# The last slot of a ViT tower works by feature halves, in banks of their own

## The edit

In slot 17 the gates' second feature halves go to banks of their own (two of s1, one of s2), the state's products run first for all three gates' first half (SA_0) and then for the second (SA_1), and gates and state update follow by halves. The output product (CU) runs by feature half, its two token halves in two banks, and the bias and the first image's addition are done by token half. X of the last image comes after CU, and ScalarE copies it behind the fourth tanh. The core of the diff:

```diff
 LAST_ORDER = (0, 8, 1, 9, 2, 10, 3, 11, 4, 12, 5, 13, 14, 15, 6, 7)
+X_COPY_BEHIND = 4
 ADDED_ORDER = [image for image in LAST_ORDER if image >= ACCUMULATED]
...
     S2_6.16 S2_7.16 PV_1.16 S2_8.16 S2_9.16 X.15 S2_10.16 S2_11.16 XT2.16 PV_2.16 PV_3.16 F.16 I.16 IC.16
-    FC.16 WO.17 G.16 GC.16 X.16 XT2.17 F.17 I.17 G.17 IC.17 FC.17 GC.17 X.17""".split()
+    FC.16 WO.17 G.16 GC.16 X.16 XT2.17 F.17 I.17 G.17 SA_0.17 SA_1.17 CU.17 X.17""".split()
 ACT_FIRST = """XT1.0 Q.0 K.0 Q2.0 K2.0 Q3.0 KP_1.0 K3.0 KP_2.0 LN1.0 EXP3.0 V.0 XT1.1 Q.1 K.1 Q2.1 K2.1 KP_1.1 K3.1 Q3.1
...
     E_4.16 E_5.16 E_6.16 E_7.16 HALF_0.16 E_8.16 E_9.16 LN2.16 E_10.16 E_11.16 XT2.16 CHI.15 HALF_1.16 X.15
-    F.16 I.16 LN2.17 G.16 XT2.17 X.16 CHI.16 F.17 I.17 G.17 X.17""".split()
+    F.16 I.16 LN2.17 G.16 XT2.17 X.16 CHI.16 GATES_0.17 GATES_1.17""".split()
 DVE_FIRST = """XT1.0 STATS1.0 DOTS_0.0 DOTS_1.0 DOTS_2.0 DOTS_3.0 DOTS_4.0 USC.1 SHIFT1.0 LOGITS.0 M_0.0 M_1.0 XT1.1 M_2.0
...
 STATE_APART = SLOTS - 3
+FINAL = SLOTS - 1
 FIRST_BODIES, LAST_BODY = 4, 15
...
         c_ready = sem("c_ready")
-        cu_ready = sem("cu_ready")
+        rest_full, rest_gates = sem("rest_full"), sem("rest_gates")
+        cu_full, cu_ready = sem("cu_full"), sem("cu_ready")
         pre_ready, tanh_ready, summed = sem("pre_ready"), sem("tanh_ready"), sem("summed")
...
             return stage[:, JOB_BANK[job], :]
+
+        def gate_half(job, m):
+
+            other = {"F": s1[:, 0], "I": s1[:, 1], "G": s2[:, 1]}
+            return other[job][:, 0:S] if m else bank(job)[:, 0:S]
+
+        def cu_half(i):
+
+            return (stage[:, 1], s2[:, 0])[i][:, 0:D]
         def residual(slot, back):
...
             split_state_hi(START)
+
+            def store_x(slot):
+
+                full(act, slot, "X")
+                act.copy(xo[:, bass.ds(slot.at(lambda t: (t - 2) * IMG), IMG)], bank("X"))\
+                   .then_inc(stage_emptied[JOB_BANK["X"]], 1)
             for name, n, slot in steps("ACT"):
...
                     last.then_inc(stage_emptied[JOB_BANK[name]], 1)
+                elif name == "GATES":
+                    for g, job in enumerate("FIG"):
+                        if n == 0:
+                            full(act, slot, job)
+                            wait(act, c_ready, slot, lambda t: t - 1)
+                        else:
+                            act.wait_ge(rest_full, g + 1)
+                        done = rest_gates if n else stage_emptied[JOB_BANK[job]]
+                        act.activation(gate[:, g, n, :], gate_half(job, n), ACT.Tanh, scale=0.5 if job in "FI" else 1.0,
+                                       bias=gate_b[:, g, n:n + 1]).then_inc(done, 1)
                 elif name == "X" and slot.back:
-                    full(act, slot, "X")
-                    act.copy(xo[:, bass.ds(slot.at(lambda t: (t - 2) * IMG), IMG)], bank("X"))\
-                       .then_inc(stage_emptied[JOB_BANK["X"]], 1)
+                    store_x(slot)
                 elif name == "MT" and slot.middle:
...
             for n, k in enumerate(LAST_ORDER):
+                if n == X_COPY_BEHIND:
+                    store_x(Slot(FINAL))
                 at = slice(k * IMG, (k + 1) * IMG)
...
             split_state_lo(START)
+            def state_half(slot, m):
+
+                f, i, g, c = gate[:, 0, m, :], gate[:, 1, m, :], gate[:, 2, m, :], c2[:, m, :]
+                if m == 0:
+                    emptied(dve, slot, "F")
+                else:
+                    dve.wait_ge(rest_gates, 1)
+                dve.scalar_tensor_tensor(out=f, in0=f, scalar=1.0, in1=c, op0=ALU.add, op1=ALU.mult)
+                if m == 0:
+                    emptied(dve, slot, "I")
+                    emptied(dve, slot, "G")
+                else:
+                    dve.wait_ge(rest_gates, 3)
+                dve.scalar_tensor_tensor(out=i, in0=i, scalar=1.0, in1=g, op0=ALU.add, op1=ALU.mult).then_inc(c_half, 1)
+                dve.wait_ge(c_half, slot.t + m)
+                dve.scalar_tensor_tensor(out=c, in0=f, scalar=0.5, in1=i, op0=ALU.mult, op1=ALU.add).then_inc(c_ready, 1)
+
             for name, n, slot in steps("DVE"):
...
                     c = c2[:, :, :].rearrange("p m t -> p (m t)")
-                    if n == 0:
+                    if slot.t == FINAL:
+                        state_half(slot, n)
+                    elif n == 0:
                         emptied(dve, slot, "F")
...
                            .then_inc(attn_ready, 1)
-            dve.wait_ge(stage_full[1], job_number(1) + 1)
-            dve.tensor_tensor(cu[:, :, :], stage[:, 1, :].rearrange("p (i c) -> p i c", i=TILES),
-                              bo_row[:, :].unsqueeze(1).to_broadcast([P, TILES, D]), ALU.add).then_inc(cu_ready, 1)
-            dve.wait_ge(cu_ready, 1)
-            dve.wait_ge(stage_emptied[1], job_number(1))
+            def finish_cu(i):
+
+                dve.wait_ge(cu_full, i + 1)
+                dve.tensor_tensor(cu[:, i, :], cu_half(i), bo_row[:, :], ALU.add).then_inc(cu_ready, 1)
+                dve.wait_ge(cu_ready, i + 1)
+
             flat_cu = cu[:, :, :].rearrange("p i c -> p (i c)")
-
-            dve.wait_ge(stage_emptied[JOB_BANK["X"]], job_number(JOB_BANK["X"]))
+            finish_cu(0)
+            wait(dve, stage_emptied[JOB_BANK["X"]], Slot(FINAL - 1), lambda t: jobs_before(t, "X") + 1)
             dve.wait_ge(reloaded, 16 * (RING - ACCUMULATED))
...
                 at = slice(k * IMG, (k + 1) * IMG)
-                dve.tensor_tensor(xo[:, at], xo[:, at], flat_cu, ALU.add).then_inc(pre_ready, 1)
+                if k == IMAGES - 1:
+                    emptied(dve, Slot(FINAL), "X")
+                if n == 0:
+                    early, late = (slice(k * IMG + i * D, k * IMG + (i + 1) * D) for i in range(2))
+                    dve.tensor_tensor(xo[:, early], xo[:, early], cu[:, 0, :], ALU.add)
+                    finish_cu(1)
+                    dve.tensor_tensor(xo[:, late], xo[:, late], cu[:, 1, :], ALU.add).then_inc(pre_ready, 1)
+                else:
+                    dve.tensor_tensor(xo[:, at], xo[:, at], flat_cu, ALU.add).then_inc(pre_ready, 1)
                 if n >= 2:
...
                         by_feature(job, WF + g, xt2, UF + g).then_inc(stage_full[JOB_BANK[job]], 1)
+                    elif slot.t == FINAL:
+                        if job == "F":
+                            pe.wait_ge(s1_emptied, S1_BANKS * IMAGES)
+                            pe.wait_ge(probs_ready, S2_BANKS * IMAGES)
+                        for m in range(2):
+                            product(gate_half(job, m), split_terms(split_weight(WF + g), xt2, slice(m * P, (m + 1) * P), EVERY))
                     else:
...
                         times_v(slot, n)
+                elif name == "SA":
+                    wait(pe, c_lo_ready, slot, lambda t: t - 1)
+                    for g, job in enumerate("FIG"):
+                        terms = split_terms(split_weight(UF + g), c_split, slice(n * P, (n + 1) * P), EVERY)
+                        product(gate_half(job, n), terms, False)\
+                            .then_inc(rest_full if n else stage_full[JOB_BANK[job]], 1)
+                elif name == "CU":
+
+                    pe.wait_ge(stage_emptied[1], job_number(1))
+                    for k in range(KT):
+                        pe.wait_ge(c_ready, IMAGES + 1 + k)
+                        for i in range(TILES):
+                            last = pe.matmul(cu_half(i), c2[:, k, i * P:(i + 1) * P], w_all[:, UX, k, :], start=(k == 0),
+                                             stop=(k == KT - 1), skip_group_check=True)
+                            if k == KT - 1:
+                                last.then_inc(cu_full, 1)
                 elif name in ("FC", "IC", "GC"):
...
-            pe.wait_ge(stage_emptied[1], job_number(1))
-            pe.wait_ge(c_ready, IMAGES + 1)
-            by_token(1, whole_terms(c2, UX))
 def _lay_out(inputs):
```

## The program it belongs to

```python
def step(c, xt):
    ft = sigmoid(xt @ wf.T + c @ uf.T + bf)
    it = sigmoid(xt @ wi.T + c @ ui.T + bi)
    gt = tanh(xt @ wc.T + c @ uc.T + bc)
    return ft * c + it * gt, None
c_final, _ = lax.scan(step, c0, x)                      # x = layernorm(h)
y = tanh(einsum('tbi,oi->tbo', x, wo) + c_final @ uo.T + bo)
h = h + y
```

## The kernel as it stood

| | |
|---|---|
| median of three runs | 571.9 us |
| the profiled execution | 570.23 us, its span 568.5 us |
| TensorE busy | 481.3 us (85%) |
| VectorE busy | 435.0 us (77%) |
| ScalarE busy | 313.5 us (55%) |
| DMA, mean over the span | 81 GB/s |
| VectorE in 550 to 560 us | 10.00 us busy of 10 |
| DMA in 550 to 555 and 555 to 560 us | 134 and 244 GB/s |

### One profiled run, no edit

The page is one execution under the profiler, slowest core; times in us unless marked ns, Lnnn a source line. Parts: engine busy times, 40 slices in busy tenths (PEclk is TensorE's granted clock), DMA queues, the critical chain, the costliest instruction groups (busy, mean ns, idle before and its releaser), DMA issues.

```text
span 568.5 us, 12423 instructions
## 1 busy us (share of the span) xinstructions
PE 481.3 (85%) x4472; PEld 400.6 (70%) x4472; DVE 435.0 (77%) x1582; ACT 313.5 (55%) x659; POOL 287.6 (51%) x484
## 2 busy tenths in 40 slices
PE   0068787999899999999999999999999999999840
PEld 0056556878788888787787878787878787787830
DVE  6756689777988798878888797879887767865366
ACT  0432365474656656574756564666647465656253
POOL 7354579756365626654584646563664040432022
PEclk9997699999999999999999999999999999999985
DMA  7442413061405240251308050524032222110029
GB/s 273 166 120 60 105 54 88 2 167 38 133 2 127 80 114 21 72 135 40 93 3 204 2 131 2 131 58 113 2 85 67 62 52 81 34 40 1 1 38 258
DMA packets 46989, 46.28 MB, mean 81 GB/s; under 512 B 5328, under 2 KB 45392, under 8 KB 46672
## 3 DMA queue, kind: packets, MB, share of 16 engines
q1 hardware_dynamic: 37808, 37.37, 24.2%
q10 hardware_dynamic: 7488, 6.56, 4.6%
q0 software_dynamic: 1632, 1.57, 1.9%
HBM read 9.56 MB, written 6.29 MB: 28 GB/s over the span
## 4 chain that ended last, share of the span: by engine, by line
PE 60%; DVE 20%; ACT 5%; POOL 5%; issue 5%; DMA 2%; SPq 1%; DVEq 0%; ACTq 0%
PE stage L1021 38%; PE s L1132 6%; PE pv L1177 6%; PE s L1158 4%; PE s L1129 3%; PE stage L1015 2%; POOL ln L537 2%; ACT xn L550 2%; DVE row_max L928 2%; DVE xo L986 2%; DVE hidden L882 2%; PE stage L1004 1%; DVE row_sum L954 1%; DVE neg_max_parts L873 1%; DMA tok_x<-x_in 1%
## 5 line engine op out<-in xcount | busy, mean ns | idle before, releaser
L699 POOL TENSOR_SCALAR_AFFINE_SELECT probs<-probs 128x256 f32<-128x256 f32 (+1 forms) x192 | 100.0, 530 | 149.4 <-ACT probs L813 147.0
L813 ACT ACTIVATE probs<-s 128x512 f32<-128x512 f32 x192 | 107.6, 598 | 26.3 <-PE s L1158 24.6
L928 DVE TENSOR_REDUCE row_max<-s 128x2 f32<-128x512 f32 x128 | 83.9, 685 | 39.7 <-PE s L1132 39.5
L1021 PE MATMUL stage<-xt_hi,w_hi 128*128 128x256 f32 x320 | 99.1, 310 | 4.4 <-DVE xt_lo L910 3.5
L1021 PE MATMUL stage<-xt_hi,w_lo 128*128 128x256 f32 x320 | 92.0, 288 | 0.0
L1021 PE MATMUL stage<-xt_lo,w_hi 128*128 128x256 f32 x320 | 91.8, 287 | 0.0
L783 ACT ACTIVATE gate<-stage,gate_b 128x256 f32<-128x256 f32 x96 | 40.0, 472 | 78.3 <-PE stage L1021 78.3
L1132 PE MATMUL s<-k_stack,q_stack 96*128 96x256 bf16 (+1 forms) x512 | 75.1, 254 | 7.7 <-DMA q_stack<-q_parts 3.1
L936 DVE CUSTOM_DVE_ANT_0 s<-s,mask_qk 128x128 f32<-128x128 f32 x256 | 65.6, 321 | 6.7 <-issue 6.7
L1021 PEld LDWEIGHTS stage<-xt_hi,w_hi 128*128 128x128 f32 x320 | 63.0, 197 | 8.7 <-issue 5.3
L1158 PE MATMUL s<-q_stack,k_stack 98*128 98x256 bf16 (+1 forms) x512 | 66.2, 251 | 1.3 <-ACT probs L813 1.0
(11 more groups left out here) (130 smaller groups left out, 1156.3 us busy)
## 6 DMA issues: line engine op xcount, KB each, us to landing
q_stack<-q_parts SPq DMA_DIRECT2D x96, 128.0 KB, 3.2
k_stack<-k_parts SPq DMA_DIRECT2D x48, 128.0 KB, 3.2
k_stack<-k_parts ACTq DMA_DIRECT2D x48, 128.0 KB, 3.2
tok_x<-x_in SPq DMA_DIRECT2D x8, 512.0 KB, 3.5
hidden<-tok_x SPq DMA_DIRECT2D x60, 64.0 KB, 2.1
out<-xo SPq DMA_DIRECT2D x10, 256.0 KB, 5.0
out<-hidden SPq DMA_DIRECT2D x8, 256.0 KB, 3.0
xo<-weights_in SPq DMA_DIRECT2D x1, 1792.0 KB, 13.5
```

The costliest lines, as they stand in the source:

```text
L699: pool.affine_select(out=own_keys, in_=own_keys, compare_op=ALU.is_ge, fill=0.0, base=0, pattern=[[0, heads], [1, P]], channel_multiplier= ...
L813: act.activation(probs[:, n % PROB_RING, :], s2[:, n % 2, :], ACT.Exp, scale=SCALE)\
L928: dve.tensor_reduce(row_max[:, 1, 2 * n - 8:2 * n - 6], s1[:, n % S1_RING, :].rearrange("p (h k) -> p h k", h=2), AX_X, ALU.max)\
L1021: last = pe.matmul(dst, lhs, rhs, start=(clear and n == 0), stop=(n == len(terms) - 1), skip_group_check=not clear)
```

## A guess before measuring

One chain without slack, 5.93 us from last state product to first finished addition, was to shrink to 3.2 to 3.7 us. Of the 2.2 to 2.7 us gain, 2.5 came off 571.9, giving 569.4 us, between 568.3 and 571.2.

## Measured

New time over old: 0.9967, so close to no change.

The kernel takes 569.15 us (median of 16 runs, 566.73 to 572.36) against 571.92 us before (16 runs, 568.99 to 574.5). The medians lie 2.8 us apart; the ratio is 0.9967 with a 95% interval of 0.9951 to 0.9983: about 1.9 us faster, between 1.0 and 2.8.

A forecast was written before the change was run, and what follows sets the result against it.

The forecast's parts named there:

- TensorE's 72 gate products keep their length, and the first feature half passes beside the second: Last slot: the gate products still end near 542.2 us, and the first feature half passes while TensorE works on the second.
- What remains: From the last state product to the first finished addition: 5.93 us shrink to 3.2 to 3.7 us.
- The half gate: After the last state product only one half gate remains, 0.39 us, taken as 2.31 / 6.
- The first token half of the product: Part of the output product that needs the second feature half; its first token half was put at 0.50 us.
- The two bias additions and two first additions: Behind the output product, done by halves, together 1.3 to 1.6 us.
- The two half updates: State update of the second feature half on VectorE: 0.35 us each if they halve, at most 0.43 us.
- the hops: Passing from engine to engine in the last chain: about 0.1 us to VectorE and 0.14 us to TensorE.
- The 5.93 us: Before the change, from the last state product at 542.20 us to the first finished addition, put at 548.13 us.
- The gain arrives whole at the end: Additions and first stores start earlier and the whole train moves, despite busy transfers in the last 8.5 us; 2.5 us off.
- The feared way out: Moved product and copy delay ScalarE's fifth tanh by more than 2.5 us, ending near 573 us; slower by over 0.5%: 0.05.

## Afterwards

### Why the prediction was right, and where its terms were off

The time was forecast as 569.4 us, 2.5 us less than before, and came out at 569.15 us. The direction and the mechanism held; the gain was forecast somewhat too large, as the ratio of the runs stands for 1.9 us (1.0 to 2.8) and the shortened stretch for 2.09 us. That the two times lie only 0.25 us apart is luck in part: 16 runs of the kernel before spread over 5.5 us, and a second series of 17 runs of it had a median of 570.56 us in place of 571.92.

- **The main cause** is that the last slot's chain, from the last state product to the first tanh, shrank from 6.02 to 3.93 us, so that the additions and the stores behind it start 2.09 us earlier. With the gates, the state and the output product whole again the stretch was 5.49 us, with the output product alone whole 4.49 us. So gates and state by feature half bring 1.00 us, the early half of the output product 0.56 us, and the output product's two token halves, followed by bias and first addition by halves, 0.53 us. These shares hold for building the change up in this order: first the token halves, then gates and state by feature half, then the early half of the product. Each stretch is read from one trace. The timed runs with gates, state and output product whole (0.9985 of the time before, 0.996 to 1.0011) fit the loss but would not show it by themselves.
- **TensorE's 72 gate products keep their length, and the first feature half passes beside the second:** right. The 72 products took 8.86 us in both traces, from 533.34 to 542.20 us before and from 537.72 to 546.58 us after. The state's first half was finished at 545.92 us, 0.66 us ahead of the last state product's end.
- **What remains was put at 3.2 to 3.7 us up to the first finished addition;** it took 550.48 - 546.58 = 3.90 us. This step failed, by its terms. The half gate was read as a sixth of a row of six (0.39 us); alone it takes 0.48 us. The first token half of the product was read as a quarter of a group of eight records (0.50 us); its two records take 0.71 us. The two bias additions and two first additions, put at 1.3 to 1.6 us, take 550.48 - 548.80 = 1.68 us. The two half updates with their gaps take 548.02 - 547.12 = 0.90 us against 0.70 to 0.86. Shorter than thought were the hops (from the end on one engine to the start on the next), 0.04 us to TensorE against 0.14, and 0.02 to 0.03 us to VectorE against about 0.1. So the gain up to the first finished addition was 5.93 - 3.90 = 2.0 us, not 2.2 to 2.7. The 5.93 us had the same fault: the end of the first addition was put at 548.13 us, a quarter into a row of four, but one such addition lasts 0.68 us, started at 547.50 us, and the first tanh behind it started at 548.22 us. Counted to the first tanh, the gain is the 2.09 us above. The trace before held a row of the right kind for the half gate: an activation of 128x256 values at 518.75 us, 0.47 us long.
- **A half cost more than half:** a VectorE operation of 512 values per partition takes 0.69 us here, one of 256 takes 0.42 us, which is 61%. The Trainium skill's "VectorE: DVE Perf Modes", section "The TRN2 errata", gives a formula for the fp32 addition, (N + 151) / 0.96 ns for N values per partition, from which 0.691 and 0.424 us come out as an estimate; the traces agree.
- **The gain arrives whole at the end:** right. From the first tanh to the end of the last addition it took 15.01 to 15.02 us in the traces of all six kernels (before, after, and the four with parts put back), and the last stores 5.08 to 5.36 us more. From the last state product to the end of the span it was 26.30 us before and 24.02 after.
- **The feared way out, that the moved product and copy hold up the fifth tanh,** did not come: the copy of 0.57 us ran at 552.85 us and ended ahead of the fifth tanh at 553.52 us, and the 15.01 us stayed. The move itself had been thought of only as a risk and was a condition of the gain: with the last image's product back ahead of the output product the stretch was 4.49 us, because TensorE had only 0.62 us free ahead of the second state half and that product takes 1.44.

### What to carry to other kernels

Where a chain of small operations ends a kernel, splitting it by the contraction index of the next product lets half of it run beside the products that still feed it; the rest of TensorE's list must then make room, as the product that nobody waits for did here. Price a half by a row of that size at the start of a chain, not by half of a large one or by a share of a pipelined row: here a half cost 61% of the whole on VectorE and 0.71 us instead of a reckoned 0.50 on TensorE. When the effect is smaller than the scatter of the whole program, read it from a stretch that begins at an event which all kernels share.

### What the runs showed of the hardware that was not expected

The program ahead of the last slot scatters by more than the change is worth. The last state product ended at 542.20 us before, at 546.58 after, and at 544.20, 542.43, 541.52 and 544.60 us in the four other traces (gates, state and product whole; product alone whole; last image's product ahead; first addition whole). Of the 4.38 us between the traces before and after, 1.16 lie ahead of 95.84 us (97.00 after), where ScalarE writes the transposed tokens of an image (`xt_hi`) for the fourth time. The rest comes in the main in steps of some 1.3 to 1.6 us: the way from one such write to the next takes usually 12.83 us in every second case, but 14.1 to 14.4 us in three cases of the trace after and in one of the trace before; in the four other traces, with the same lists of steps up to the last slot, in one, two, none and two, in the order above. In the first of the three the trace after shows (stretch, its length, busy us of PE, PEld, DVE, ACT, POOL, then granted clock, DMA share, GB/s):

```profile
157.00:160.00 3.00, 2.86 (x29) 1.87 (x30) 2.96 (x20) 1.98 (x5) 1.14 (x3) 0.60 0.00 0
160.00:163.00 3.00, 3.00 (x25) 2.88 (x24) 2.49 (x17) 1.33 (x3) 0.89 (x2) 0.83 0.02 5
```

and the trace before, in the same place:

```profile
157.00:169.50 12.50, 12.50 (x132) 11.33 (x125) 10.08 (x47) 6.97 (x17) 7.41 (x17) 1.00 0.01 2
```

The granted clock of TensorE was between its two levels of 1.2 and 2.4 GHz on average there (0.60 and 0.83), so it ran at the lower one for part of the 6 us. Just ahead of it, TensorE had waited 0.37 us for a transfer into `q_stack` and 0.99 us for `xn`; but in the trace before it waited 0.41 and 0.94 us in the same place, and its clock stayed at 1.00, so these waits alone do not explain the fall. Why the clock falls in one execution and not in the other was not tried, and whether the change makes it rarer or more frequent is open.

On TensorE, one group of output products took 0.71 us with two records, 1.12 with four and 1.98 with eight when TensorE had waited ahead of it: about 0.21 us for each record and 0.29 us once. In a row without a break, with the last image's product put back ahead, groups of two records followed each other every 0.43 us. The Trainium skill says in "TensorE: Matmul & The Clock Gate", section "Step-by-step: what each phase is for", that a matmul's drain (the time in which its last values pass through the array) overlaps the next matmul, and that a single one cannot hide it. The 0.43 us agree in kind; how much of the 0.29 us is such a drain, no run here shows.

On VectorE, the halved first addition neither gained nor lost: the stretch was 3.93 us with it and 3.93 us with one whole addition. The half addition between the two bias additions ended the second of them 0.27 us later, and the other half behind it was done 0.27 us sooner than a whole one.
